# Cross-attention and a mixture of experts: the experts' products take whole fp32 operands in place of fp32r pairs, and GpSimd's gathers and scatters use static index columns

**Trace summary.** How to read it: one execution, slowest core, us unless ns; L and a number is a source line. 1 busy time by engine, 2 the same in 40 slices (tenths; PEclk the granted TensorE clock), 3 DMA queues, 4 the chain that set the end, 5 groups by cost and what they waited for, 6 DMA issues and landing times. The chain is left out here.

```text
span 1028.0 us, 21144 instructions
## 1 busy us (share of the span) xinstructions
PE 778.2 (76%) x5619; PEld 662.2 (64%) x5620; DVE 612.7 (60%) x1207; ACT 408.7 (40%) x844; POOL 412.2 (40%) x862
## 2 busy tenths in 40 slices
PE   2656796669666966697669401699999999999993
PEld 2545585558555755575557301688888888888883
DVE  4534564457445744574445199667777767767763
ACT  2234453345333533353336160543343344334331
POOL 6111331233123312331122384156666666666662
PEclk9678988898889888898889855599999999999998
DMA  5556634673467346744661590023333333333332
GB/s 126 70 78 73 102 77 82 84 112 67 80 84 112 67 77 86 110 69 75 83 84 46 202 360 5 17 43 52 57 57 52 57 54 55 52 57 52 57 53 26
DMA packets 60068, 81.01 MB, mean 79 GB/s; under 512 B 10880, under 2 KB 43296, under 8 KB 59904
## 3 DMA queue, kind: packets, MB, share of 16 engines
q1 hardware_dynamic: 46400, 61.67, 32.8%
q0 software_dynamic: 13632, 18.91, 11.9%
HBM read 37.01 MB, written 17.83 MB: 53 GB/s over the span
## 5 line engine op out<-in xcount | busy, mean ns | idle before, releaser
L581 DVE TENSOR_REDUCE neg_max<-scores 128x2 f32<-128x512 f32 x256 | 174.1, 688 | 240.6 <-PE scores L406 238.7
L483 ACT ACTIVATE probs<-scoresT 128x512 f32<-128x512 f32 x256 | 147.5, 592 | 245.2 <-PE scoresT L417 243.9
L406 PE MATMUL scores<-k_stack,q_stack 128*128 128x256 f32 x512 | 125.6, 332 | 147.4 <-DMA q_stack<-zeros 111.1
L406 PEld LDWEIGHTS scores<-k_stack,q_stack 128*128 128x128 f32 x512 | 89.7, 217 | 182.6 <-issue 170.9
L1048 POOL DMA_INDIRECT out_rows<-y,to_rows x71 | 115.1, 1621 | 78.3 <-POOL to_rows L1041 29.9
L683 POOL TENSOR_TENSOR norm<-mv,eps 128x2 f32<-128x2 f32 x32 | 6.2, 195 | 332.5 <-DVE mv L552 331.8
L417 PE MATMUL scoresT<-q_stack,k_stack 128*128 128x256 f32 x512 | 123.9, 328 | 0.5 <-ACT probs L483 0.5
L1150 DVE TENSOR_TENSOR gate_in<-hb_ps,b_all 128x512 f32<-128x512 f32 x71 | 49.1, 692 | 88.8 <-PE hb_ps L1066 88.0
L1115 ACT ACTIVATE y<-y_biased,weight 128x256 f32<-128x256 f32 x71 | 36.1, 509 | 163.1 <-DVE y_biased L1141 139.5
L1031 POOL DMA_INDIRECT rows<-token_rows,from_rows x71 | 73.4, 1034 | 58.7 <-POOL from_rows L1027 58.7
L417 PEld LDWEIGHTS scoresT<-q_stack,k_stack 128*128 128x128 f32 x512 | 88.6, 215 | 4.5 <-issue 0.7
(11 more groups left out here) (177 smaller groups left out, 1936.6 us busy)
## 6 DMA issues: line engine op xcount, KB each, us to landing
k_stack<-k_hi SPq DMA_DIRECT2D x32, 256.0 KB, 6.1
q_stack<-q_hi SPq DMA_DIRECT2D x32, 256.0 KB, 10.5
w_raw<-in_W1T SPq DMA_DIRECT2D x8, 1024.0 KB, 8.5
x_rows<-in_x SPq DMA_DIRECT2D x16, 256.0 KB, 8.7
ctxT<-in_ctxT SPq DMA_DIRECT2D x16, 256.0 KB, 2.8
k_stack<-k_lo SPq DMA_DIRECT2D x16, 256.0 KB, 6.0
q_stack<-q_lo SPq DMA_DIRECT2D x16, 256.0 KB, 12.2
x_again<-in_x SPq DMA_DIRECT2D x16, 256.0 KB, 2.9
```

Source lines behind the costliest of these rows:

```text
L406: last = nc.tensor.matmul(mx[:, h % 2, t * TOK:(t + 1) * TOK], qs[par][:, h, t * P:(t + 1) * P], ks[par][:, h, :], start=True, stop=True)
L483: nc.scalar.activation(probs[:, h % 8, :], st[:, h % 2, :], ACT.Exp).then_inc(s["exp_done"], 1)
L581: nc.vector.tensor_reduce(neg_max[:, :, h:h + 1], mx[:, h % 2, :].rearrange("p (t k) -> p t k", t=QT), AX.X, ALU.max, negate=True).then_in ...
```

**Starting point.**

- time, median of 3: 1029.2 us
- span of the profiled execution: 1028.0 us
- busy PE / PEld / DVE / ACT / POOL: 778.2 / 662.2 / 612.7 / 408.7 / 412.2 us
- window 593 to 658 us (routing): PE, DVE, ACT, POOL busy; granted clock: 19.31, 63.27, 30.04, 34.89 us; 0.53
- window 700 to 800 us (experts): PE, DVE, ACT, POOL busy; granted clock: 100.00, 71.10, 39.31, 62.32 us; 1.00
- window 800 to 900 us: the same: 100.00, 71.93, 39.02, 62.39 us; 1.00
- experts: starts of neighbouring fp32r products, 512 / 256 columns: 0.23 / 0.115 us
- routing: the eight VectorE steps on 128x256 between 594.0 and 628.8 us (L862, L863, L865, L868, L872): 33.2 us in sum
- routing: the load of `b1` (4 MB), issued at 594.7 us, to landing: 20.9 us
- routing: DMA in the page's 24th slice (591 to 617 us): 360 GB/s
- last product of the kernel ends: 1013.5 us

**Computes.**

```python
x = x + xattn(layernorm(x), ctx, ctx)           # 16 heads of 16; softmax(q k^T) v, then Wo
# the experts, on xn = layernorm(x):
gate_scores = softmax(einsum('btd,ed->bte', xn, Wg))
topk_val, topk_idx = top_k(gate_scores, 2)
topk_val = topk_val / (topk_val.sum(-1) + 1e-9)
comb = (one_hot(topk_idx, 8) * topk_val[..., None]).sum(-2)
for e in range(8):
    h = einsum('btd,hd->bth', xn, W1[e]) + b1[e]
    a, b = split(h, 2)
    eo = einsum('bth,dh->btd', a * sigmoid(b), Wo) + bo     # one Wo for all experts
    out = out + eo * comb[..., e:e+1]
x = x + out
```

**Patch.** The weights of W1 and Wo stay as they are loaded: one fp32 tensor each, all loaded in the routing; before, half of W1 was loaded at the attention's end. The splits, on ScalarE, GpSimd and VectorE, are gone, and so are those of xT and gT. Each product of the experts is one fp32 product in place of three fp32r ones. The expert's weight for a token multiplies g (in the instruction that forms it), and the bias is added as `bo2 * weight` in the instruction that moves y out of PSUM, so that ScalarE's separate scaling is gone. GpSimd's loop is written out 71 times; each gather and scatter reads its column of the index table at a fixed place, with no copy before it.

```diff
@@ attention, sync
-            if at(i, BATCH):
-                sp.wait_ge(s["scoresT_filled"], BATCH * HEADS)
-                for e in range(EXPERTS // 2):
-                    sp.dma_start(keep["w1_raw"][:, :, e, :], expert_w1(io, e)).then_inc(keep["w1_in"][e], 16)
@@ routing, sync
-        for e in range(E // 2, E):
-            sp.dma_start(w1_raw[:, :, e, :], expert_w1(io, e)).then_inc(w1_in[e], 16)
-        sp.dma_start(wo_raw[:], io["WoT"].rearrange("(c p) n -> p c n", p=P)).then_inc(s["wo_in"], 16)
+        for e in range(E):
+            sp.dma_start(w1[:, :, e, :], expert_w1(io, e)).then_inc(w1_in, 16)
+        sp.dma_start(wo[:], io["WoT"].rearrange("(c p) n -> p c n", p=P)).then_inc(s["wo_in"], 16)
...
@@ routing, scalar
-        for e in range(E):
-            act.wait_ge(w1_in[e], 16)
-            nc.scalar.activation(w1_hi[:, :, e, :], w1_raw[:, :, e, :], ACT.Copy).then_inc(s["w1_hi_done"], 1)
-        act.wait_ge(s["wo_in"], 16)
-        nc.scalar.activation(wo_hi[:], wo_raw[:], ACT.Copy).then_inc(s["wo_hi_done"], 1)
@@ routing, gpsimd
-        for e in range(E - 1):
-            pool.wait_ge(s["w1_hi_done"], e + 1)
-            nc.gpsimd.tensor_tensor(w1_lo[:, :, e, :], w1_raw[:, :, e, :], w1_hi[:, :, e, :].bitcast(F32),
-                                    ALU.subtract).then_inc(s["w1_lo_done"], 1)
-        pool.wait_ge(s["wo_hi_done"], 1)
-        nc.gpsimd.tensor_tensor(wo_lo[:], wo_raw[:], wo_hi[:].bitcast(F32), ALU.subtract).then_inc(s["wo_lo_done"], 1)
@@ routing, vector
-        dve.wait_ge(s["w1_hi_done"], E)
-        tt(w1_lo[:, :, E - 1, :], w1_raw[:, :, E - 1, :], w1_hi[:, :, E - 1, :].bitcast(F32), ALU.subtract
-           ).then_inc(s["w1_lo_done"], 1)
@@ experts, gpsimd
-            rows_there(pool, t - 2, par)
-            nc.gpsimd.tensor_copy(from_rows[par][:], keep["gather_idx"][:, bass.ds(t, 1)]
-                                  ).then_inc(s["from_rows_set"], 1)
...
+        for t in range(SLOT_TILES):
+            if t + 2 < SLOT_TILES:
+                gather(t + 2)
+            past(pool, s["y_done"], t)
+            at_least(pool, s["scattered"], t - 1, 16, 16)
+            nc.gpsimd.indirect_dma_start(
+                out=io["out"], in_=y[t % 2][:], in_offset=None, compute_op=ALU.add,
+                out_offset=bass.IndirectOffsetOnAxis(ap=keep["scatter_idx"][:, t:t + 1], axis=0)
+            ).then_inc(s["scattered"], 16)
@@ experts, tensor
-                nc.tensor.matmul(out, xT_hi[par][:, c, :], w_hi, start=first, stop=False)
-                nc.tensor.matmul(out, xT_hi[par][:, c, :], w_lo, start=False, stop=False)
-                last = nc.tensor.matmul(out, xT_lo[par][:, c, :], w_hi, start=False, stop=(c == KC - 1))
+                last = nc.tensor.matmul(out, xT[par][:, c, :], w1[:, c].rearrange("p e h -> p (e h)")[:, cols],
+                                        start=(c == 0), stop=(c == KC - 1))
...
-                for c in range(HC):
-                    nc.tensor.matmul(out, gT_hi[:, c, :], wo_hi[:, c, :], start=(c == 0), stop=False)
-                    nc.tensor.matmul(out, gT_hi[:, c, :], wo_lo[:, c, :], start=False, stop=False)
-                past(pe, s["gT_lo_done"], t - 2)
-                for c in range(HC):
-                    last = nc.tensor.matmul(out, gT_lo[:, c, :], wo_hi[:, c, :], start=False, stop=(c == HC - 1))
+                for c in range(HC):
+                    last = nc.tensor.matmul(out, gT[:, c, :], wo[:, c, :], start=(c == 0), stop=(c == HC - 1))
@@ experts, scalar: gT and xT are one copy each, no scaling of y
-                nc.scalar.activation(y[par][:], y_biased[:], ACT.Copy,
-                                     scale=weight[:, bass.ds(t - 2, 1)]).then_inc(s["y_done"], 1)
@@ experts, vector: no gT_lo, no xT_lo
-                nc.vector.tensor_tensor(y_biased[:], y_ps[:, par, 0:D], bo2[:], ALU.add
-                                        ).then_inc(s["y_biased_done"], 1)
+                nc.vector.scalar_tensor_tensor(out=y[par][:], in0=bo2[:], scalar=weight[:, bass.ds(t - 2, 1)],
+                                               in1=y_ps[:, par, 0:D], op0=ALU.mult, op1=ALU.add
+                                               ).then_inc(s["y_done"], 1)
...
-                nc.vector.tensor_tensor(g[:], up[:], sig[:], ALU.mult).then_inc(s["g_done"], 1)
+                nc.vector.scalar_tensor_tensor(out=g[:], in0=up[:], scalar=weight[:, bass.ds(t, 1)], in1=sig[:],
+                                               op0=ALU.mult, op1=ALU.mult).then_inc(s["g_done"], 1)
```

More of the change, by code:

```diff
@@ L762, in routing_program @@
     gather_idx, scatter_idx, tile_expert = keep["gather_idx"], keep["scatter_idx"], keep["tile_expert"]
-    w1_hi, w1_lo, w1_raw = keep["w1_hi"], keep["w1_lo"], keep["w1_raw"]
-    wo_raw, wo_hi, wo_lo = sb("wo2_raw", [P, HID // P, D]), keep["wo_hi"], keep["wo_lo"]
+    w1, wo = keep["w1"], keep["wo"]
     rank_ps = ctx.enter_context(nc.psum_tensor("rank_ps", [P, 512], F32))
@@ L768, in routing_program @@
     s = {n: sem("r_" + n) for n in (
-        "consts_in wo_in b1_in w1_hi_done w1_lo_done wo_hi_done wo_lo_done dve_step "
+        "consts_in wo_in b1_in dve_step "
         "exp_done picks_ready ones_ready counted ranked tile_hot_ready token_hot_ready hot_used slots_found comb_ready "
@@ L788, in _ @@
         sp.wait_ge(s["b1_in"], 32)
+        sp.wait_ge(s["wo_in"], 16)
+        sp.wait_ge(w1_in, 16 * E)
     @block.scalar
@@ L806, in _ @@
                                  scale=put["token"][:, c % NT:c % NT + 1]).then_inc(s["token_hot_ready"], 1)
-    @block.gpsimd
-    def _(pool):
-        for e in range(E - 1):
-            pool.wait_ge(s["w1_hi_done"], e + 1)
-            nc.gpsimd.tensor_tensor(w1_lo[:, :, e, :], w1_raw[:, :, e, :], w1_hi[:, :, e, :].bitcast(F32),
-                                    ALU.subtract).then_inc(s["w1_lo_done"], 1)
-        pool.wait_ge(s["wo_hi_done"], 1)
-        nc.gpsimd.tensor_tensor(wo_lo[:], wo_raw[:], wo_hi[:].bitcast(F32), ALU.subtract).then_inc(s["wo_lo_done"], 1)
     @block.tensor
@@ L970, in expert_program @@
     HC = HID // P
-    ident, w1_hi, w1_lo, wo_hi, wo_lo = (keep[n] for n in ("ident", "w1_hi", "w1_lo", "wo_hi", "wo_lo"))
+    ident, w1, wo = keep["ident"], keep["w1"], keep["wo"]
     b1, bo2, tile_expert = keep["b1"], keep["bo2"], keep["tile_expert"]
     rows = [sb(f"rows{p}", [P, ROW]) for p in range(2)]
-    from_rows = [sb(f"from_rows{p}", [P, 1], U32) for p in range(2)]
-    to_rows = [sb(f"to_rows{p}", [P, 1], U32) for p in range(2)]
     weight = sb("weight", [P, SLOT_COLS])
-    xT_hi = [sb(f"xT_hi{p}", [P, KC, P], F32R) for p in range(2)]
-    xT_lo = [sb(f"xT_lo{p}", [P, KC, P], F32R) for p in range(2)]
+    xT = [sb(f"xT{p}", [P, KC, P]) for p in range(2)]
     gate_in, sig, up = sb("gate_in", [P, HID]), sb("sig", [P, HID]), sb("up", [P, HID])
     g = sb("g", [P, HID])
-    gT_hi, gT_lo = sb("gT_hi", [P, HC, P], F32R), sb("gT_lo", [P, HC, P], F32R)
-    y_biased = sb("y_biased", [P, D])
+    gT = sb("gT", [P, HC, P])
     y = [sb(f"y{p}", [P, D]) for p in range(2)]
@@ L989, in expert_program @@
     s = {n: sem("e_" + n) for n in (
-        "xT_filled xT_hi_done xT_lo_done weight_saved hb_filled ha_filled gate_in_done "
-        "sig_done up_done g_done gT_filled gT_hi_done gT_lo_done y_filled y_biased_done y_done "
-        "gathers_begun scatters_begun from_rows_set to_rows_set scattered").split()}
+        "xT_filled xT_done weight_saved hb_filled ha_filled gate_in_done "
+        "sig_done up_done g_done gT_filled gT_done y_filled y_done scattered").split()}
     def active(t, lag):
@@ L1022, in _, with gather @@
     def _(pool):
-        def gather(t, par):
+        def gather(t):
             past(pool, s["xT_filled"], t - 2)
             past(pool, s["weight_saved"], t - 2)
-            rows_there(pool, t - 2, par)
-            nc.gpsimd.tensor_copy(from_rows[par][:], keep["gather_idx"][:, bass.ds(t, 1)]
-                                  ).then_inc(s["from_rows_set"], 1)
-            past(pool, s["from_rows_set"], t)
-            pool.sem_inc(s["gathers_begun"], 1)
-            nc.gpsimd.indirect_dma_start(
-                out=rows[par][:], out_offset=None, in_=io["rows"],
-                in_offset=bass.IndirectOffsetOnAxis(ap=from_rows[par][:], axis=0)
-            ).then_inc(gathered[par], 16)
@@ L1036, in iteration @@
[L1036 to L1051, removed]
@@ L1053, in _ @@
-        gather(0, 0)
-        run(pool, iteration)
+            nc.gpsimd.indirect_dma_start(
+                out=rows[t % 2][:], out_offset=None, in_=io["rows"],
+                in_offset=bass.IndirectOffsetOnAxis(ap=keep["gather_idx"][:, t:t + 1], axis=0)
+            ).then_inc(gathered[t % 2], 16)
+        gather(0)
+        gather(1)
+        for t in range(SLOT_TILES):
[7 more added lines that the diff above has]
+            ).then_inc(s["scattered"], 16)
@@ L1059, in first_product @@
         def first_product(t, par, e, half, out, filled):
-            first = True
```

(66 more changed lines are left out.)

**Outcome.** Run time went up by 56.0%.

The changed kernel takes 1604.76 us (median of 4 runs, 1603.6 to 1606.67) against 1028.62 us: a ratio of 1.5601, 95% interval 1.5578 to 1.5623. The forecast was 1072 us.

What follows compares the result with a forecast made beforehand. The prediction took TensorE to set the pace in the experts and VectorE's chain to end last in the routing. It summed 1029 + 79 (fp32 products) - 29 (routing) - 7 (start and tail) = 1072 us, range 1056 to 1090.

Steps and rivals of the forecast that it cites:

- the sentence that GpSimd's part is off TensorE's path: Experts: split copies on ScalarE and VectorE and GpSimd's index copies are off TensorE's path; losing them gives nothing.
- fp32 products: per tile, times 71: Experts, TensorE: a tile takes 5.96 us against 4.85 with whole fp32 products; over 71 tiles +79 us (+62 to +94).
- up to the first product of the experts: Routing and experts' start: net -29 us from the shortened VectorE chain, and 1 or 2 us less at the start.
- from the last product to the end: Kernel's end: a slower TensorE leaves no scatter backlog, so the 14.5 us tail shrinks by some 5.
- The estimate from the attention's column groups: Experts' products: 256-column fp32 instructions take 0.22 to 0.25 us each, if the four 32-column groups run side by side.
- The routing's gain: Routing: VectorE's steps speed up without GpSimd's subtractions beside them, 29.8 us less; net -29 after W1's loads.
- The loads that now queue in the routing: Routing: W1's first 4 MB queue ahead of the routing weights' store, some 10 us later, costing perhaps 1 us.
- the forecast's eight steps: Routing, VectorE: eight 128x256 steps take 33.2 us beside GpSimd's subtractions; at 0.42 each, 29.8 us less.
- The strongest way to the other side: Experts: fp32 costs only three fp32r products, scatters' 4.7 us set the pace, ending near 990 us; faster overall given 0.04.

**Why the prediction was wrong.**

**The main cause.** The kernel became 1.56 times as long because GpSimd's written-out loop put the scatter of tile t, where it had been that of tile t-2, between the gathers of tiles t+2 and t+3. Each gather then waited for a y that TensorE forms two iterations later, and that y waited, through TensorE's own order, for the gather. With the scatter put back two tiles behind, and all else of the change kept, the kernel took 1064.62 us against 1604.76. With that order alone put into the kernel before, it took 1602.58 us against 1027.47.

**The step that failed** was the sentence that GpSimd's part is off TensorE's path, so that its change gives nothing. It priced what was removed there, two index copies for each tile, and took the rest of the loop for the same loop with static columns. What it put at nothing measured 540 us (1604.76 against 1064.62). Neither the forecast nor the description of the change names the new order, and the kernel has it: `active(t, -2)` with `y_done` of t-2 became a plain `past(pool, s["y_done"], t)`. GpSimd was busy only some 62 us of 100 in the experts, and it is busy even less after (20.63 us), so no sum of busy times could show this. The gather is off the critical path only as long as it is issued ahead of need.

**Where the 539 us go.** TensorE waits 409.8 us for the gathered rows, about 6 us for each of 69 tiles, and 7.9 us in all with the scatter put back: 402 us. Most of the rest is the clock. The wait leaves TensorE idle, and the product that follows it runs at a granted clock of 0.52 (window 901.8 to 905.5 us of the kernel after), close to the lower of its two levels (1.2 GHz). That product took 3.29 us from its start to the next product's (902.22 to 905.51), where it takes 1.72 us with the scatter put back (823.75 to 825.47). With the transposes before it (0.48 against 0.22 us) that is 1.8 us for this tile. The mean of 63 tiles is the same (3.25 and 0.48 us), which makes some 124 us for 69. 402 + 124 = 526 of the 539.4 us between the spans; the other 13 us were not traced. Behind a short wait this was not seen: after 0.46 us of waiting, in the kernel with the scatter one tile behind, the granted clock was 1.00 (829.6 to 831.6 us) and the same product took 1.72 us (829.86 to 831.58). That the clock's part would vanish if TensorE were kept busy through the wait is worked out from these rows; no run tried it. The Trainium skill, "TensorE: Matmul & The Clock Gate", section "HAM oscillation — how this bites in real kernels", describes a kernel whose every stretch of products begins cold after a wait for a DMA; by that page the trace agrees, with 0.52 behind this wait of 5.84 us and 1.00 in the window from 905.5 to 910 us.

**The terms that were forecast came out, once the order was put back.** That kernel's span of 1062.8 us stands against 1028.0:

| term | forecast | measured |
|---|---|---|
| fp32 products: per tile, times 71 | 5.96 - 4.85 us, +79 | 5.82 - 4.84 us, +69 |
| up to the first product of the experts | -29, and -2 at the start | 635.5 against 665.7 us, -30 |
| from the last product to the end | -5 | 11.3 against 14.5 us, -3 |
| sum | +43, without the order | +36; spans +34.8 |

- An fp32 product costs 3.7 times what an fp32r one does, where the forecast said about four times. Eight instructions of 256 columns, four products, take 1.72 us from the start of the first to the next product (825.47 to 827.19), 0.43 us for a product; an fp32r one was started every 0.115 us. The estimate from the attention's column groups (0.22 to 0.25 us for an instruction) was right, or just too high: 0.215 us was measured; the eight instructions of 512 columns take 0.43 us each, not 0.45. The Trainium skill, "FP8 and Floating Point Precision", section "TensorE Precision Notes", gives four passes for true fp32; by that page the trace agrees, with 3.7. So three fp32r products are cheaper than one fp32 product: the change of operands alone costs time in the experts.
- The routing's gain is what the forecast said. GpSimd's subtractions are gone, and VectorE's steps on 128x256 take 0.42 us where they took up to 4.64. The loads that now queue in the routing cost nothing that shows: the first product of the experts starts 30 us earlier, about as much as the forecast's eight steps save. One row of the routing in the kernel after, from the timeline:

```profile
595.58 0.42 DVE L834 SCALAR_TENSOR_TENSOR masked<-top,score 128x256 f32<-128x256 f32 x1
```

  The same step took 4.60 us before, beside seven subtractions of GpSimd that took 32.41 us, 4.63 each. A step of VectorE with one input (L864, at 603.17 us of the kernel before) took 0.42 us beside the same subtractions. So it is not VectorE as a whole that was slowed, and not the transfers: the DMA engines moved 357 GB/s in the window from 593 to 630 us after, with the steps at 0.42. The Trainium skill, "SBUF — State Buffer", section "Who interferes with whom", says that VectorE's instructions with two SBUF inputs contend with GpSimd's that read SBUF, and that the order of issue decides which of them blocks; by that page the trace agrees, before and after.
- The strongest way to the other side named in the forecast did not occur: fp32 products at the price of three fp32r ones, which it also called two passes, though two would be less than three. The price measured was 3.7 fp32r products.

**What to carry to other kernels.**

When a loop is written out or rewritten, compare for each in-order queue which tile's work stands next to which, not only what each instruction costs: a gather that follows a scatter waits for whatever the scatter waits for. Write the cycle down (gather, transpose, products, y, scatter, gather) and count how many iterations it spans. Here a scatter two tiles behind the loop costs nothing, one tile behind costs 20 us, and none behind costs 540. Two large waits in the list of groups (here TensorE's 409.8 us for rows that GpSimd gathers, and GpSimd's 754.0 us for a y that TensorE's product feeds), beside a chain that says "issue", are how such a cycle looks in a profile.

**What was not expected of the hardware.**

The wait costs more than its own length: behind 6 us of waiting TensorE's next product ran at a granted clock of 0.52 in one tile, which added 1.8 us there; taken for each tile that is nearly a quarter of the whole loss. And two kernels that differ in every product of the experts, fp32 in one and three times as many fp32r products in the other, came out within 2.2 us of each other (1604.76 and 1602.58 us) once the same cycle held them; the one with fp32 products gains 30 us in the routing, and takes 0.38 us longer for each tile (13.73 against 13.35 us).
